# Constant products in TensorE's first waits, reordered first loads and two early K loads in a decoder layer

**Profile.** One profiled execution on the slowest core, in us unless ns is written; L12 is line 12 of the kernel. 1 busy time (PEld: TensorE's weight loads), 2 busy tenths in 40 slices (PEclk: granted clock), 3 DMA queues, 4 the chain that ended last, 5 costly groups with the idle time before them and its releaser, 6 DMA issues.

```text
span 459.4 us, 9787 instructions
## 1 busy us (share of the span) xinstructions
PE 377.2 (82%) x2939; PEld 217.3 (47%) x2940; DVE 285.7 (62%) x815; ACT 253.0 (55%) x510; POOL 182.3 (40%) x307
## 2 busy tenths in 40 slices
PE   3677999998999989988989989876697999999500
PEld 0422344444444444533435454434376887778400
DVE  4566588888888888763466776855754344334162
ACT  1101467776567666567667777764524556556314
POOL 3433354555652333232220105374731444444443
PEclk9856799999799999988989999997889999999955
DMA  5472023430122113102654212010112222221152
GB/s 201 147 223 77 24 69 128 163 122 34 38 71 90 49 48 88 37 29 73 172 127 106 72 56 69 31 37 23 54 46 56 65 58 63 63 63 34 36 183 92
DMA packets 30736, 36.94 MB, mean 80 GB/s; under 512 B 4685, under 2 KB 24285, under 8 KB 30573
## 3 DMA queue, kind: packets, MB, share of 16 engines
q1 hardware_dynamic: 20840, 24.17, 17.4%
q10 hardware_dynamic: 7589, 7.65, 5.9%
q0 software_dynamic: 2272, 4.69, 3.1%
HBM read 24.55 MB, written 11.77 MB: 79 GB/s over the span
## 4 chain that ended last, share of the span: by engine, by line
PE 57%; DVE 16%; ACT 7%; issue 7%; DMA 6%; POOL 4%; SPq 1%; ACTq 0%; POOLq 0%; DVEq 0%
PE ov L605 8%; PE sc L549 6%; DVE neg_max L1283 6%; PE mT L793 5%; PE st L585 5%; PE sc L778 4%; PE st L778 4%; PE ov L598 3%; ACT probs L896 2%; DMA Q<-q_rows 2%; PE sc L552 2%; PE tb L634 2%; PE oT L615 2%; PE st L578 1%; PE st L580 1%
## 5 line engine op out<-in xcount | busy, mean ns | idle before, releaser
L1283 DVE TENSOR_REDUCE neg_max<-sc 128x1 f32<-128x384 f32 (+4 forms) x240 | 137.2, 595 | 56.6 <-PE sc L552 33.2
L896 ACT ACTIVATE probs<-st 128x512 f32<-128x512 f32 (+1 forms) x176 | 93.9, 560 | 64.6 <-PE st L585 62.5
L549 PE MATMUL sc<-K,Q 72*128 72x128 bf16 (+3 forms) x256 | 69.7, 326 | 15.0 <-DVE neg_max L1283 7.0
L1502 POOL TENSOR_SCALAR_AFFINE_SELECT probs<-probs 128x512 f32<-128x512 f32 x64 | 41.0, 642 | 84.3 <-ACT probs L896 83.6
L585 PE MATMUL st<-Q,K 75*128 75x512 bf16 (+3 forms) x256 | 66.3, 312 | 5.3 <-ACT probs L896 4.3
L1600 POOL DMA_INDIRECT y_pairs<-probs,t_at x39 | 37.2, 953 | 58.5 <-ACT probs L1014 57.2
L549 PEld LDWEIGHTS sc<-K,Q 72*128 72x128 bf16 x256 | 21.3, 100 | 60.8 <-DVE neg_max L1283 45.1
L605 PE MATMUL ov<-probs,v_unit 128*32 128x128 f32 (+3 forms) x512 | 46.8, 457 | 1.0 <-POOL probs L1502 1.0
L891 ACT ACTIVATE probs<-st 77x512 f32<-77x512 f32 x64 | 37.4, 594 | 18.3 <-PE st L580 17.7
L552 PE MATMUL sc<-causal,ident_bf 128*128 128x128 bf16 (+2 forms) x176 | 46.1, 262 | 0.0
L1375 DVE COPY t_at<-early 128x2 uint32<-128x2 uint32 x39 | 7.1, 182 | 47.7 <-PE tb L770 47.7
(11 more groups left out here) (238 smaller groups left out, 697.7 us busy)
## 6 DMA issues: line engine op xcount, KB each, us to landing
Q<-q_rows SPq DMA_DIRECT2D x32, 288.0 KB
early<-x_sorted SPq DMA_DIRECT2D x39, 65.0 KB, 1.8
probs<-y_pairs SPq DMA_DIRECT2D x8, 256.0 KB, 5.0
q_rows<-xparts SPq DMA_DIRECT2D x12, 128.0 KB, 2.6
early<-in_w_gate ACTq DMA_DIRECT2D x2, 748.0 KB, 6.0
early<-in_w_up ACTq DMA_DIRECT2D x2, 748.0 KB, 4.2
k_rows<-parts SPq DMA_DIRECT2D x3, 384.0 KB, 2.9
K<-k_rows SPq DMA_DIRECT2D x16, 72.0 KB
```

Of the source, the lines that this page charges most:

```text
L549: nc.tensor.matmul(bank[:, n * w:(n + 1) * w], Q[0:ROWS, u.k, g, i * P:(i + 1) * P], K[0:ROWS, u.k, 0:w], start=(n == 0), stop=False, skip ...
L896: nc.scalar.activation(probs[:, u.off % 2, a:a + w], bank[:, 0:w], ACT.Exp, scale=float(HD) ** -0.5).then_inc(p_ready, 1)
L1283: nc.vector.tensor_reduce(to, of, AX_X, ALU.max, negate=True).then_inc(s_used, 1)
L1502: pool.affine_select(out=diag, in_=diag, compare_op=ALU.is_ge, fill=0.0, base=0, pattern=[[0, G], [1, P]], channel_multiplier=-1).then_inc ...
```

**Timings so far.**

| what | value |
|---|---|
| median time (3 runs: 463.42, 461.92, 461.91) | 461.92 us |
| profiled execution: its time, its span | 461.26 us, 459.4 us |
| TensorE products busy | 377.2 us (82%) |
| VectorE, ScalarE, GpSimd busy | 285.7 (62%), 253.0 (55%), 182.3 us (40%) |
| mean granted TensorE clock | 0.907 |
| first score product of units 0, 1, 2, 3 | at 24.92, 33.14, 45.37, 58.98 us |
| one row-maximum reduce (L1283), mean | 0.595 us |
| one cast of 128x512 on ScalarE (L837) | 0.62 us |

**Task.**

```python
B, S, D = 4, 512, 128            # x: (B, S, D)
N_HEADS, N_KV_HEADS, HEAD_DIM = 16, 4, 8
q = (x @ wq).reshape(B, S, 16, 8); k = (x @ wk).reshape(B, S, 4, 8); v = (x @ wv).reshape(B, S, 4, 8)
q = _apply_rope(q, cos, sin);      k = _apply_rope(k, cos, sin)
scores = einsum('bshd,bthd->bhst', q, k) * scale      # k, v repeated over 4 heads
attn = softmax(where(causal, scores, -inf))
x = _layernorm(x + einsum('bhst,bthd->bshd', attn, v).reshape(B, S, D) @ wo)
x = _layernorm(x + cross_attention(x, ctx, mask))
x = _layernorm(x + moe_ffn(x))
```

**Modification.** TensorE gets products of a constant tile (512 columns, bfloat16, results unused): 14 before it waits for x, 26 between the V products and the first scores, and one in each step of the first two slots. VectorE sets that tile first. The loads are issued in another order, and three users wait for their own semaphores. The bfloat16 cast of Q's first part for batch 0 moves from VectorE to ScalarE. The K rows of units 0 and 1 are loaded ahead of the wait for Q's store.

```diff
+BUSY_TO_X, BUSY_TO_SCORES = 14, 26
+KEYS_FIRST = 2
+        busy = probs[:, 0, 0:S // 2].bitcast(BF16)
 # sync (loads)
             for to, of in ((wk_sb[:, :], wk), (wkr_sb[:, :], wk_rot), (xT_sb, xT)):
                 sp.dma_start(to, of).then_inc(loaded_x, 16)
+            for to, of in ((wq_sb[:, :], wq), (wqr_sb[:, :], wq_rot)):
+                sp.dma_start(to, of).then_inc(loaded_wq, 16)
             for to, of in ((kc_sb, k_cos), (ks_sb, k_sin)):
                 sp.dma_start(to, of).then_inc(loaded_k, 16)
-            for to, of in ((wq_sb[:, :], wq), (wqr_sb[:, :], wq_rot), (qc_sb, q_cos), (qs_sb, q_sin), (wv_sb[:, :], wv)):
+            sp.dma_start(wv_sb[:, :], wv).then_inc(loaded_wv, 16)
+            for to, of in ((qc_sb, q_cos), (qs_sb, q_sin)):
                 sp.dma_start(to, of).then_inc(loaded_q, 16)
...
-                if not u.cross:
-                    sp.dma_start(K[0:ROWS, k, :],
-                                 k_rows[batch * KV + k].rearrange("d r p t -> (d r p) t")).then_inc(qk_in[k], 16)
+                if not u.cross and not (isinstance(u.it, int) and BODY * u.it + u.off < KEYS_FIRST):
+                    load_keys(k, batch)
+            def load_keys(k, batch):
+                sp.dma_start(K[0:ROWS, k, :], k_rows[batch * KV + k].rearrange("d r p t -> (d r p) t")).then_inc(qk_in[k], 16)
...
+            for k in range(KEYS_FIRST):
+                load_keys(k, 0)
             sp.wait_ge(q_stored[0], PARTS * 16)
             units(0)
 # tensor
+            def keep_busy(n, to=mT):
+                for _ in range(n):
+                    nc.tensor.matmul(to[:, :], busy[:, 0:P], busy[:, :], start=True, stop=True)
+            pe.wait_ge(busy_set, 1)
+            keep_busy(BUSY_TO_X)
             pe.wait_ge(loaded_x, 16 * 3)
...
-            pe.wait_ge(loaded_q, 16 * 5)
+            pe.wait_ge(loaded_wq, 16 * 2)
...
             project_q(1)
+            pe.wait_ge(loaded_wv, 16)
...
             last.then_inc(v_mm, 1)
+            keep_busy(BUSY_TO_SCORES)
             pe.wait_ge(rot_used, 2)
...
                     if c < n_new:
                         scores(new, c)
+                    if isinstance(it, int) and it == 0 and k < 2:
+                        keep_busy(1, st[0])
                     if c < n_now:
                         shifted(now, c)
 # scalar
             nc.scalar.copy(parts[:, 0, 1, :], k_rest).then_inc(mid_s, 1)
+            act.wait_ge(roped_s, 2)
+            nc.scalar.copy(parts[:, 1, 0, :], roped).then_inc(hi_s, 1)
             store_q(act, 0)
 # vector
+            nc.vector.memset(probs[:, 0, 0:S // 2], 1.0).then_inc(busy_set, 1)
...
-                    dve.wait_ge(*(loaded_k, 16 * 2) if n == 0 else (loaded_q, 16 * 5))
+                    dve.wait_ge(*(loaded_k, 16 * 2) if n == 0 else (loaded_q, 16 * 2))
...
                 nc.vector.tensor_tensor(roped, rope_a, rope_b, ALU.add).then_inc(roped_s, 1)
-                dve.wait_ge(roped_s, n + 1)
-                dve.wait_ge(hi_s, n)
-                nc.vector.tensor_copy(parts[:, n, 0, :], roped).then_inc(hi_s, 1)
                 dve.wait_ge(hi_s, n + 1)
```

More of the change, by code:

```diff
@@ L335, in decoder @@
             sem(n) for n in ("loaded_x", "loaded_k", "loaded_q", "loaded", "down_loaded", "const_0", "consts", "rows_set"))
+        loaded_wq, loaded_wv, busy_set = (sem(n) for n in ("loaded_wq", "loaded_wv", "busy_set"))
         w_loaded = [sem(f"w_loaded{n}") for n in range(4)]
```

**Estimate beforehand.** The prediction took TensorE's clock, not work, as the shortage in the first 60 us. Gains of 2.6 us before the scores and 6.2 after, less 1.0 for the slots, made 7.8: 454.3 us, between 450.5 and 459.0.

**After the run.** The edit saved 1.4% of the run time.

The changed kernel took 456.09 us (median of 4 runs, 452.93 to 460.37) where the kernel before took 462.67 in the same comparison. The ratio is 0.9856, with a 95% interval of 0.9813 to 0.9899: faster by 1.0 to 1.9%. The slowest of the changed kernel's four runs, at 460.37 us, counts as a slow run and is left out of the ratio. The profiled execution of the changed kernel took 457.48 us, with a span of 455.7 and a mean granted clock of 0.928 (before: 461.26, 459.4 and 0.907). Two other runs of it, at 0.937 and 0.939, took 452.93 and 454.70 us, so the profile shows one of its less lucky executions.

The account below looks back on a forecast made before the run.

Parts of the forecast that it names:

- That the clock was the shortage: First 60 us: TensorE is short of clock, not work; it idles 6.34 us before the first scores, granted clock there 0.50.
- the same products run at half speed: Q's projection: the same pair of products takes 1.02 us at 12.35 but 2.02 at 37.44.
- Start of the scores: Ahead of the first scores: shorter projections, cast and K landing, partly overlapped by VectorE's chain and table loads, counted as 2.6 us.
- two of its terms: Ahead of the first scores: Q's cast moved to ScalarE gives 0.6 us; K no longer landing behind Q gives perhaps 0.4.
- Units 0, 1 and 2: After the first scores: gains of 1.7, 2.7 and 1.8 us, together 6.2, as half-speed Q products and scores speed up.
- The working for unit 0: Unit 0 takes 8.2 us; ten reduces of 0.595 need about 6.0, so 1.7 is to be had.
- The slots' products as a cost: First two slots: twenty constant products at about 0.2 us each, mostly under VectorE's reduces; 1.0 us taken off the gain.
- The way to slower: Before the scores: clock falls, 26 products hold TensorE 11 us, scores start 3 us late; about 465 us; slower 0.06.
- The 14 products ahead of x: Start: constant products in both waits give full clock before x lands; K and Q projections shrink by about 1.5 us.
- The sum of 7.8: Whole kernel: 2.6 before the scores plus 6.2 after, less 1.0 for the slots; later units pass it on.

**Why the prediction was right on the time, and where its sum was wrong.**

The main cause of the gain is TensorE's clock in units 0 to 2, held up by the constant products, and those inside the first two slots are the part that could not be left out here. The granted clock was 0.50 before and 0.71 after in 25 to 30, 0.50 and 1.00 in 30 to 40. The changed kernel took 456.09 us against 462.67 (ratio 0.9856). Without any constant product, all else kept, it took 462.02 us, no faster than before (461.25 in that comparison). The constant products alone, added to the old kernel, gave 457.93 us against 461.25 (ratio 0.9927); whether the reordered loads, the cast and the early K loads add to that is not settled, as the intervals overlap (0.9886 to 0.9968, and 0.9813 to 0.9899 for the whole change). Without only the slots' products the kernel took 461.05 against 461.25, no gain at all.

- **That the clock was the shortage, and that the same products run at half speed: right.** A pair of Q's projection products inside unit 1 takes 2.02 us before, at a granted clock of 0.50, and 1.02 after, at 1.00. The two halves of the K products at the start stood 1.70 us apart after an idle start and 0.88 apart behind constant products.
- **Start of the scores, 2.6 us earlier by the prediction: 1.97 measured (24.92 to 22.95), and two of its terms brought nothing there.** The cast moved off VectorE left the chain, but the chain then went through K's store (3.14 us) and not Q's. Loading K ahead did not shorten the wait: from the queue's first issue of Q to the first score it was 4.04 us before (20.88 to 24.92) and 4.42 after (18.53 to 22.95). The two K issues, 0.36 us each, moved ahead of Q's, and Q itself now lands last. Without any constant products the scores started only 0.86 us earlier; the rest is the 14 products ahead of x.
- **Units 0, 1 and 2: 1.7, 2.7 and 1.8 us forecast, 0.32, 2.45 and 0.63 measured in the profiled execution.** At full clock throughout, the same units gained 1.48, 2.47 and 2.24 (6.74, 9.76 and 11.37 us, with the 14 products left out), 6.19 in all where 6.2 was forecast. The step that failed is the silent assumption that the clock, once up, stays up: it fell at about 24.4 and 45, and again at 59 in unit 3 (0.50 in 24.5 to 27.7, 45.0 to 48.0 and 59.0 to 65.0); that unit took 13.40 us where it took 10.51 before. That last fall took back 2.9 of the 5.4 us won by then.
- **The working for unit 0: wrong, though its size held.** It took ten row-maximum reduces at the mean of 0.595 us, about 6.0, out of a unit of 8.2 us, which leaves 2.2 and not the 1.7 that it wrote. The trace has eleven in each unit, four of 0.55 us and seven of 0.69, by an estimate from these some 7.0 in unit 0; the mean that it used mixes them with shorter ones of later stages (64 of 0.474 us). For the same reason the two slots hold 22 constant products and not twenty.
- **The slots' products as a cost, 1.0 us taken off: the step with the wrong sign.** The prediction gave the clock to the 40 products ahead of the scores. These alone left it to fall at 26.8, in steps in which TensorE waits for VectorE's reduces (TensorE busy 4.34 of 5 us); it was back only at about 37, and the kernel took 461.05 us. In the changed kernel it fell too, at about 24.4, and was back at 28. The slots' products alone, without the 40, took 458.50 against 461.47 (ratio 0.9944).
- **The way to slower, that the thin V products let the clock fall and the 26 then run at half speed: not seen in the changed kernel.** The 26 took 5.78 us, 0.22 each, at full clock (1.00 from 15 to 21.3). Its first half is real, though: without any constant product the clock fell at about 16.9, while the V products ran without a gap.
- **The 14 products ahead of x: worth less than counted.** Without them the scores started 1.23 us later, and the time was 454.79 us, not to be told from the changed kernel's; in that profile unit 0 ran at full clock and made the delay good.

That the time lies near the forecast 454.3 is in part luck. (The sum of 7.8, taken from 461.92, gives 454.1.) The span of the profiled execution shrank by 3.7 us and not 7.8: the start gave 0.6 less and units 0 to 2 gave 2.8 less than forecast, unit 3 lost 2.9, the 1.0 for the slots was not lost (their products are in the unit lengths), and 1.2 came behind the start of unit 4, which was not traced. The falls in units 0, 2 and 3 cost 1.16, 1.61 and 2.88 us against the same units at full clock; without them this execution of 457.48 us would have taken some 451.8, by an estimate from these lengths. So the forecast, which reckoned with no fall, stands between an execution without falls and this one.

What stays open: why the clock falls where it does. An idle wait of 1.68 us ahead of the scores stood before a fall in one profile and before none in another (34 products ahead of the scores). At unit 3 a wait of 0.69 us for ScalarE stands in the kernel before, with the clock full behind it, and in the changed one, with the granted clock at 0.60 in 58.5 to 59.0 and at 0.50 after it. Open too is why the reordered loads, the cast and the early K loads without constant products were not faster in the median, in spite of a start 0.86 us earlier: their profiled execution, the fastest of ten, did keep the gain (span 458.1 us, 459.4 before), the other nine took longer. Their ten runs had mean clocks of 0.892 to 0.908, those of the kernel before in the same comparison 0.899 to 0.917.

**What to carry to other kernels.**

Where TensorE alternates with another engine in short steps, look at the granted clock of that stretch and at one product that stands at both clocks (here the Q pair, 2.02 us at 0.50 and 1.02 at 1.00). An otherwise useless product in each step was worth more here than it cost (456.09 us with them, ratio 0.9856; 461.05 without, ratio 1.0003), and covering the long wait ahead was not enough, where the steps behind it are full of short ones. Judge such a change over many runs and by the unit lengths in the trace, since a single fall of the clock in a later unit (2.9 us) is larger than what any one unit won (2.5 at most). Moving one load ahead gained nothing here while another landed later: with K loaded early, the first scores waited for Q.

**What was not expected of the hardware.**

The records' granted clock of 1.00 at the start did not say here that TensorE was at full speed: the stretch from 5 to 10 us reads 1.00 both before and after, while the same K products start 1.70 us apart in one and 0.88 in the other. There the starts of like products were the better witness.

A mere 2.21 us without work, ahead of the Q products in the kernel with the constant products alone, was followed by half clock (granted clock 0.50 from 11.0 to 14.0, 2.01 us for a pair that takes 1.02 at 1.00), whereas 1.68 us ahead of the scores was survived in one of two profiles. And the clock also fell with no idle time at all ahead of it: in the kernel without constant products it did so at about 16.9, in the midst of the V products, with TensorE at work without a gap since x had landed at about 6.8.

The time from the issue of Q's last store to its landing was 4.02 us in the profile with 34 constant products ahead of the scores; it was 2.05 in the chain of the kernel before, and none of Q's first three stores took over 2.7 in the changed kernel. The eight added products cannot be the reason, as TensorE came to them after 21 us and the store had landed at 20.75. The first score stood 1.97 us later than in the changed kernel, as much as the whole change had won there.
